# Causal attention: ScalarE copies Q and K of the next batch ahead of the exponentials of unit 0 instead of behind them

## Chip, cores and metric

The kernel runs on one core of one Trainium2 chip. The metric is the device time of one execution in microseconds (us), lower is better. Engines: TensorE (PE in the profile, its weight loads PEld), VectorE (DVE), ScalarE (ACT), GpSimd (POOL) and SyncE (SP).

## The reference

Two transformer-like blocks follow one another on x of 16 batches x 256 rows x 128 columns. The change is in the attention of the second block, which is causal and has 16 heads of 8 columns:

```python
q = split_heads(x @ Wq.T); k = split_heads(x @ Wk.T); v = split_heads(x @ Wv.T)
sim = jnp.einsum('bhid,bhjd->bhij', q, k) / math.sqrt(hd)
sim = jnp.where(causal_mask, neg, sim)
exp_sim = jnp.exp(sim - max(sim))
denom = jnp.sum(exp_sim, axis=-1, keepdims=True) + jnp.exp(denom_bias)
out = jnp.einsum('bhij,bhjd->bhid', exp_sim / denom, v)
return out.transpose(0, 2, 1, 3).reshape(b, n, d) @ Wo.T + bo
```

The result is multiplied with a gate and added to x. Before it lie a layer norm, a windowed attention, a mixture of eight experts, a second layer norm and a gating network; the change leaves them as they are.

## The kernel before

The program is written with one instruction stream for each engine. Nothing plans the order: each stream is written out by hand, and the engines wait for each other on counting semaphores. Every engine does its stream strictly in order, so an instruction that waits holds up all that stand behind it on its engine.

The causal attention is the last part of the kernel, from about 420 us to the end. It goes over the 16 batches n = 0 to 15. On each engine `each_late` calls `step(n, par, age, left)`: n = 0 to 3 written out, 4 to 13 as a loop of two steps a turn (an even and an odd n), 14 and 15 written out. `age` is n up to 3, `left` says how many batches are still to come (at most 2), `par` is n modulo 2 and picks one of two buffers.

The 256 query rows of a batch are eight blocks of 32 rows (j = 0 to 7). Block j needs 32 (j + 1) keys. The blocks are put into six units, u = 0 to 5: (5), (3, 0), (6), (2, 1), (4), (7). A unit's scores fill one of three PSUM slots (u modulo 3), and its exponentials one of three SBUF buffers (PR1; the third of them is called XNS in the trace, the other two PRS).

What one batch needs, in the names of the code:

- TensorE `qk` (line 753): Q and K of a batch into the PSUM bank psX. `v` (line 763): V into the same bank. `project` (line 814): the out-projection of batch n - 3, also into psX. `scores` (lines 779, 785): scores of a unit and the mask on its diagonal blocks. `values` (line 802): probabilities times V, and the row sums, in three portions after the scores of units 2, 3 and 4; they are those of batch n - 1.
- ScalarE `take_qk` (line 1027): one copy of Q and K of a batch from psX to qkT in SBUF, which counts `k_ready` up. `probs` (line 1038): exp(score - maximum), 4 instructions for a unit with one block and 8 for one with two. `spread` (line 1049): V into a block-diagonal layout. `keep_sums` (line 1056), `keep_out` (line 1062): results of `values` and `project` out of PSUM.
- VectorE `largest` (line 1314): the row maxima of a unit. `turn` (line 1325): transposes the exponentials of a unit, for the value matmuls. `invert` (lines 1334 to 1346): the four steps to the inverse of the row sums of batch n - 2, of which line 1338 adds the bias to the sums.
- GpSimd `widen` (lines 550, 552): from qkT the masked K (kz) and Q (qy) for the scores of the batch, after the wait for `k_ready`. After it in the stream: `stage`, a copy of x for the batch after next, `scale` of batch n - 2 and `finish` of batch n - 3.

In one step TensorE's order is: scores of unit 0, Q and K of batch n + 1, scores of units 1 and 2, the wait for `k_ready` of batch n + 1 (the projection overwrites the bank that the copy reads), projection of batch n - 3, values (which wait until all six units of batch n - 1 are turned), scores 3, values, scores 4, values, V of batch n + 1, scores 5. VectorE's order is: maximum of unit u, transpose of unit u - 2 (for u = 0 and 1 those of units 4 and 5 of batch n - 1), and one of the four steps of `invert` after each of the first four units. The scores of a unit wait until the exponentials have been taken from the slot three units back.

The wait of `take_qk` is for the matmuls of `qk`, and for the scores of the batch before last to be done with the buffer.

Of the kernel before, what the change touches and what calls it, by code (L numbers as in the profile page):

```python
# [152 lines left out]
def after(eng, sem, value):  # L153

    if isinstance(value, int) and value <= 0:
        return
    eng.wait_ge(sem, value)
# [15 lines left out]
def each_late(eng, step):  # L173


    for n in range(4):
        step(n, n % 2, n, 2)
    with eng.Fori(4, B - 3, 2) as n:
        step(n, 0, 3, 2)
        step(n + 1, 1, 3, 2)  # L180
    step(B - 2, 0, 3, 1)
    step(B - 1, 1, 3, 0)
# [40 lines left out]
def two_blocks(nc, d, out):  # L223
    ds = bass.ds
    with ExitStack() as ctx:
# [704 lines left out]
        def _(act):  # L930
# [88 lines left out]
            def causal():  # L1019
                A = L1  # L1020
                psO, psX = PS[3][:, 0, :], PS[3][:, 1, :]

                def take_qk(n, par):

                    act.wait_ge(A.qk_made, n + 1)
                    after(act, A.scores_made, A.U * n - A.U)
                    act.activation(qkT[:, par, :], psX[:, :], ACT.Copy).then_inc(A.k_ready, 1)  # L1027

                def probs(n, par, u):

                    slot = u % A.SLOTS
                    after(act, A.turned, A.U * n + u + 1 - A.SLOTS)
                    act.wait_ge(A.max_made, A.U * n + u + 1)
                    for j, at, kn in A.segments(u):
                        for i in (0, 1):
                            for g in (0, 1):
                                to, src = 2 * at + (2 * i + g) * kn, at + g * kn
                                last = act.activation(PR1[slot][:, to:to + kn], PS[slot][:, i, src:src + kn], ACT.Exp,  # L1038
                                                      bias=MX1[:, slot, j, i, g:g + 1])
                    last.then_inc(A.probs_made, 1)  # L1040

                def spread(n, par):

                    act.wait_ge(A.v_made, n + 1)
                    after(act, A.pv_made, n - 1)
                    for h in range(HG):
                        dst = Vbd[32 * h:32 * h + 32, par, :, :].rearrange("p k (g h d) -> p (k g) h d", h=HG, d=HD)
                        src = psX[32 * h:32 * h + 32, 0:S].rearrange("p (k d) -> p k d", d=HD)
                        v = act.activation(dst[:, :, h, :], src, ACT.Copy)
                    v.then_inc(A.v_ready, 1)  # L1050

                def keep_sums(n, par):

                    act.wait_ge(A.pv_made, n + 1)
                    after(act, A.o_ready, n - 1)
                    act.activation(OS[:, par, :], psO[:, :], ACT.Copy).then_inc(A.sums_kept, 1)

                def keep_out(n, par):

                    act.wait_ge(A.out_made, n + 1)  # L1060
                    after(act, A.biased, n - 1)
                    act.activation(TH[:, par, 0:2, :].rearrange("p t d -> p (t d)"), psX[:, 0:S], ACT.Copy
                                   ).then_inc(A.out_taken, 1)

                def step(n, par, age, left):
                    if age == 0:
                        take_qk(n, par)
                        spread(n, par)
                    for u in range(A.U):
                        probs(n, par, u)  # L1070
                        if u == 0 and left:
                            take_qk(n + 1, 1 - par)
                        if u == 2 and age == 3:
                            keep_out(n - 3, 1 - par)
                        if u == 4 and left:
                            spread(n + 1, 1 - par)
                        if u == 5 and age:
                            keep_sums(n - 1, 1 - par)
                    if not left:
                        keep_out(n - 2, par)  # L1080
                        keep_sums(n, par)
                        keep_out(n - 1, 1 - par)
                        keep_out(n, par)

                each_late(act, step)

            act.wait_ge(vbd_zeroed, 1)
# [414 lines left out]
```

## Time and profile before

| | |
|---|---|
| three timed runs | median 661.65 us (660.29 to 665.42) |
| profiled execution, own time | 665.04 us |
| its span | 663.2 us |
| busy share of the span | PE 79%, PEld 53%, DVE 69%, ACT 62%, POOL 32% |
| chain that ended last, by engine | PE 52%, DVE 24%, ACT 9%, issue 10%, POOL 2%, DMA 1% |
| granted TensorE clock, 531 to 545 us | 1.00 |
| busy in those 14 us | PE 12.39, PEld 8.17, DVE 12.51, ACT 12.13, POOL 6.27 us |

The span is the time between the first and the last instruction of the profiled execution; some 1.8 us of its own time lie around it. Busy shares are a mean over very different parts; the last two lines of the table are a stretch of about one batch in the middle of the causal attention. The chain is followed back from the last instruction, at each step to what released it.

### The profile page before, as it was taken

What the parts mean: (1) busy time and instruction counts of PE and PEld (TensorE: products, weight loads), DVE (VectorE), ACT (ScalarE), POOL (GpSimd) and SP (SyncE); (2) the same over time, 40 slices, a digit from 0 to 9 for tenths busy, and PEclk for the clock granted to TensorE, in tenths of its full rate; (3) what the DMA queues carried; (4) which work ended last, traced back from release to release, by engine and by line L of the source; (5) the groups of instructions that cost most, each with busy time, mean ns of one, the idle gap of its engine ahead of it and who ended that gap; (6) DMA issues with size and microseconds to landing.
All of it is one profiled execution on the core that took longest, in us unless ns stands there. A gap on an engine that the chain in (4) does not pass through costs nothing.

```text
span 663.2 us, 19670 instructions
## 1 busy us (share of the span) xinstructions
PE 521.8 (79%) x8000; PEld 351.7 (53%) x8000; DVE 454.4 (69%) x870; ACT 413.9 (62%) x1074; POOL 211.1 (32%) x242
## 2 busy tenths in 40 slices
PE   3988875988988788732789799678888998999872
PEld 3966654777777666521322232455556655666541
DVE  6698995112111799859457767498999889988980
ACT  3577751432433977523446656698888888888860
POOL 5247700000000678529200000322354543544323
PEclk9998997999999999965579989799999999999997
DMA  9421120132421121000214242000000000000000
GB/s 281 115 58 54 53 74 2 46 103 74 136 84 36 48 55 37 2 1 0 64 32 89 46 89 62 1 2 3 10 10 10 8 16 8 8 8 8 18 10 24
DMA packets 27466, 29.63 MB, mean 45 GB/s; under 512 B 4881, under 2 KB 19218, under 8 KB 27410
## 3 DMA queue, kind: packets, MB, share of 16 engines
q1 hardware_dynamic: 25362, 24.64, 13.9%
q0 software_dynamic: 2048, 4.20, 2.2%
q8 instruction: 40, 0.66, 0.4%
q14 instruction: 16, 0.13, 0.1%
HBM read 12.84 MB, written 9.70 MB: 34 GB/s over the span
## 4 chain that ended last, share of the span: by engine, by line
PE 52%; DVE 24%; issue 10%; ACT 9%; POOL 2%; DMA 1%; DVEq 0%; ACTq 0%; POOLq 0%
PE ps L802 11%; PE ps L871 7%; PE ps L779 6%; PE ps L892 5%; DVE BIG L1325 4%; DVE MX L1314 4%; PE ps L863 3%; PE ps L908 3%; DVE BIG L1280 3%; ACT BIG L1098 3%; PE ps L700 3%; PE ps L708 2%; PE ps L653 2%; PE ps L899 2%; PE ps L904 2%
## 5 line engine op out<-in xcount | busy, mean ns | idle before, releaser
L1314 DVE TENSOR_REDUCE MX<-ps 128x4 f32<-128x768 f32 (+7 forms) x128 | 92.1, 739 | 30.5 <-PE ps L785 30.5
L1038 ACT ACTIVATE PRS<-ps,MX 128x128 f32<-128x128 f32 (+5 forms) x384 | 102.5, 397 | 10.5 <-DVE MX L1314 9.7
L779 PE MATMUL ps<-kz,qy 64*128 64x320 f32 (+7 forms) x512 | 87.3, 448 | 8.5 <-ACT XNS L1038 4.8
L517 POOL DMA_INDIRECT BIG<-y_rows,SLOT x32 | 30.3, 946 | 146.5 <-DMA y_rows<-GATES 137.1
L550 POOL TENSOR_TENSOR kz<-qkT,cf 128x512 f32<-128x512 f32 x16 | 16.6, 1040 | 186.3 <-ACT qkT L1027 186.3
L1098 ACT ACTIVATE BIG<-ps,b 128x336 f32<-128x336 f32 x64 | 33.2, 541 | 55.9 <-PE ps L863 54.4
L1381 DVE TENSOR_TENSOR GATES<-ps,b 112x384 f32<-112x384 f32 x16 | 8.9, 558 | 83.0 <-PE ps L871 83.0
L802 PE MATMUL ps<-BIG,Vbd 128*32 128x256 f32 (+7 forms) x1024 | 55.4, 294 | 8.9 <-DVE BIG L1325 8.1
L1038 ACT ACTIVATE XNS<-ps,MX 128x224 f32<-128x224 f32 (+1 forms) x128 | 48.6, 464 | 20.9 <-DVE MX L1314 20.9
L1325 DVE STREAM_TRANSPOSE BIG<-PRS 128x768 f32<-128x768 f32 (+2 forms) x96 | 57.1, 621 | 0.0
L779 PEld LDWEIGHTS ps<-kz,qy 64*128 64x128 f32 x512 | 41.1, 189 | 29.6 <-issue 20.4
L802 PE MATMUL ps<-BIG,cf 128*32 128x256 f32 (+7 forms) x1024 | 52.7, 291 | 0.0
L985 ACT ACTIVATE PRS<-PRS 128x896 f32<-128x896 f32 (+1 forms) x32 | 32.2, 1006 | 30.5 <-DVE PRS L1272 30.1
L871 PE MATMUL ps<-BIG 128*112 128x128 f32 x384 | 43.9, 274 | 6.1 <-ACT BIG L1098 6.1
L871 PEld LDWEIGHTS ps<-BIG 128*112 128x112 f32 x384 | 42.3, 177 | 10.3 <-issue 5.3
L863 PE MATMUL ps<-BIG 128*128 128x336 f32 x128 | 39.5, 464 | 4.2 <-DVE BIG L1376 2.6
L1266 DVE TENSOR_REDUCE MX<-ps 128x16 f32<-128x1024 f32 x32 | 38.4, 1199 | 5.3 <-PE ps L688 4.8
L612 PE MATMUL ps<-cf,XNS 128*128 128x128 f32 x64 | 17.7, 433 | 30.4 <-DVE XNS L1173 30.4
L653 PE MATMUL ps<-w_out,oT 128*128 128x128 f32 x64 | 12.9, 330 | 34.6 <-DVE oT L1259 34.6
L802 PEld LDWEIGHTS ps<-BIG,Vbd 128*32 128x32 f32 x1024 | 27.1, 110 | 23.6 <-DVE BIG L1325 11.5
L508 POOL DMA_INDIRECT xin_rows<-XN,SLOT x32 | 31.4, 980 | 25.6 <-DVE SLOT L1237 16.2
L1272 DVE TENSOR_TENSOR PRS<-ps,MX 128x1024 f32<-128x1024 f32 x32 | 38.4, 1198 | 0.1
(158 smaller groups left out, 1162.6 us busy)
## 6 DMA issues: line engine op xcount, KB each, us to landing
BIG<-BIG SPq DMA_DIRECT2D x48, 128.0 KB, 2.3
BIG<-in_L_ffn_W_dram SPq DMA_DIRECT2D x16, 256.0 KB, 3.5
xin_rows<-zeros SPq DMA_DIRECT2D x1, 2688.0 KB
BIG<-xin_rows SPq DMA_DIRECT2D x8, 336.0 KB, 4.8
y_rows<-GATES SPq DMA_DIRECT2D x8, 336.0 KB, 2.9
X<-in_L_attn_x_dram SPq DMA_DIRECT2D x4, 512.0 KB, 6.4
out_dram<-OB SPq DMA_DIRECT2D x16, 128.0 KB, 1.8
b<-in_L_ffn_b_dram SPq DMA_DIRECT2D x1, 512.0 KB, 5.0
```

What stands on the lines that cost most here:

```text
L779: pe.matmul(both, q, kz[r:r + 64, par, :, 0:kn], start=(at == 0), stop=False, skip_group_check=True, tile_position=(r, 0))
L802: last = pe.matmul(psO[32 * g:32 * g + 32, part * S + q0:part * S + S], w, PT1[:, par, g, kb, q0:S], start=first and part == 0, stop=True, ...
L863: pe.matmul(PS[1 + (k % 4) // 2][:, k % 2, 0:C2], W1s[:, par, P * f:P * f + P], EBT[:, par, C2 * h:C2 * h + C2], start=True, stop=True).th ...
L871: t = pe.matmul(PS[3][0:ER, h, D * i:D * i + D], HT[:, f, at:at + ER], W2s[:, par, f, :], start=(f == 0), stop=(f == FC - 1))
L892: pe.matmul(PS[2 - 2 * p][:, s, :], cn_w1[:, :], U[:, 2 * p + s, :], start=True, stop=True).then_inc(f["h1"], 1)
L985: act.activation(part, part, ACT.Exp).then_inc(A.probs_made, 1)
L1038: last = act.activation(PR1[slot][:, to:to + kn], PS[slot][:, i, src:src + kn], ACT.Exp, bias=MX1[:, slot, j, i, g:g + 1])
L1098: act.activation(HT[:, f, C2 * h:C2 * h + C2], PS[1 + (k % 4) // 2][:, k % 2, 0:C2], ACT.Gelu, bias=b1[:, ds(FC * e + f, 1)]).then_inc(moe ...
L1266: dve.tensor_reduce(MX[:, u, :], PS[u][:, :, :].rearrange("p g (j k) -> p (g j) k", k=64), AX.X, ALU.max).then_inc(A.largest_found, 1)
L1272: dve.tensor_tensor(PR[:, u, :, :].rearrange("p g (j k) -> p (g j) k", k=64), PS[u][:, :, :].rearrange("p i (j k) -> p (i j) k", k=64), MX ...
L1314: a = dve.tensor_reduce(MX1[:, slot, j, :, :], PS[slot][:, :, at:at + 2 * kn].rearrange("p i (g k) -> p i g k", g=2), AX.X, ALU.max, negat ...
L1325: a = dve.transpose(PT1[:, par, :, 0:j + 1, 32 * j:32 * j + 32], PR1[slot][:, 2 * at:2 * at + 4 * kn].rearrange("p (g k q) -> p g k q", g= ...
```

## The change

In ScalarE's step of the causal attention the call of `take_qk` for the next batch is moved ahead of `probs` of unit 0. Nothing is added or taken away, and the other engines' streams stay the same.

```diff
                     for u in range(A.U):
-                        probs(n, par, u)
                         if u == 0 and left:
                             take_qk(n + 1, 1 - par)
+                        probs(n, par, u)
                         if u == 2 and age == 3:
                             keep_out(n - 3, 1 - par)
```

It acts in the steps 0 to 14; in step 15 there is no next batch.

## Rows read from the trace of the kernel before

**Rows 1.** chain that ended last, batches 8 and 9: start, us, what

```profile
536.18 0.71 PE ps L814 x4
536.90 1.51 PE ps L802 x32
...
549.26 1.23 DVE BIG L1325
550.54 1.51 PE ps L802 x32
```

**Rows 2.** waits from 430 us on: who for whom, total us, times, longest

```profile
PE ps L814 <- ACT qkT L1027: 15.0, 12, 1.4
```

**Rows 3.** timeline of VectorE, batch 8: start, us, what, idle before

```profile
530.90 1.23 DVE L1314 TENSOR_REDUCE MX<-ps 128x4 f32<-128x1024 f32 x1 [1.31 <-PE ps L785]
...
535.54 1.23 DVE L1325 STREAM_TRANSPOSE BIG<-XNS 128x1024 f32<-128x1024 f32 x1
...
536.69 0.52 DVE L1338 TENSOR_TENSOR RC<-DT,ebias 128x32 f32<-128x32 f32 x1
...
538.13 0.96 DVE L1325 STREAM_TRANSPOSE BIG<-PRS 128x768 f32<-128x768 f32 x1
```

**Rows 4.** timeline of TensorE, batch 8

```profile
531.54 1.13 PE L753 MATMUL ps<-xT,w_qkv 128*128 128x256 f32 x4
...
536.18 0.71 PE L814 MATMUL ps<-w_out,oT 128*128 128x128 f32 x4 [1.35 <-ACT qkT L1027]
...
543.41 1.13 PE L779 MATMUL ps<-kz,qy 64*128 64x512 f32 x4
```

**Rows 5.** timeline of ScalarE, batch 8

```profile
534.08 1.39 ACT L1038 ACTIVATE PRS<-ps,MX 128x192 f32<-128x192 f32 x4
535.29 0.66 ACT L1027 ACTIVATE qkT<-ps 128x512 f32<-128x512 f32 x1
...
535.77 1.93 ACT L1038 ACTIVATE PRS<-ps,MX 128x128 f32<-128x128 f32 x8
...
538.25 1.47 ACT L1038 ACTIVATE XNS<-ps,MX 128x224 f32<-128x224 f32 x4 [0.55 <-DVE MX L1314]
...
545.87 1.57 ACT L1038 ACTIVATE XNS<-ps,MX 128x256 f32<-128x256 f32 x4 [0.81 <-DVE MX L1314]
```

**Rows 6.** timeline of GpSimd, batch 8

```profile
536.12 1.04 POOL L550 TENSOR_TENSOR kz<-qkT,cf 128x512 f32<-128x512 f32 x1 [4.97 <-ACT qkT L1027]
...
537.12 1.89 POOL L552 TENSOR_TENSOR qy<-qkT,cf 128x1024 f32<-128x1024 f32 x1
```

**Rows 7.** timeline of VectorE, batch 15

```profile
632.37 0.17 DVE L1338 TENSOR_TENSOR RC<-DT,ebias 128x32 f32<-128x32 f32 x1
...
633.45 0.96 DVE L1325 STREAM_TRANSPOSE BIG<-PRS 128x768 f32<-128x768 f32 x1
```

**Rows 8.** timeline of ScalarE, TensorE and VectorE, batches 0 and 1

```profile
423.96 1.28 ACT L1038 ACT_TABLE_LOAD   x1
...
425.29 1.70 PE L753 MATMUL ps<-xT,w_qkv 128*128 128x256 f32 x4
...
426.46 1.36 ACT L1038 ACTIVATE PRS<-ps,MX 128x192 f32<-128x192 f32 x4 [1.22 <-DVE MX L1314]
...
427.69 0.61 ACT L1027 ACTIVATE qkT<-ps 128x512 f32<-128x512 f32 x1
...
429.53 1.86 ACT L1038 ACTIVATE PRS<-ps,MX 128x128 f32<-128x128 f32 x8 [1.23 <-DVE MX L1314]
...
437.12 1.10 PE L753 MATMUL ps<-xT,w_qkv 128*128 128x256 f32 x4 [1.52 <-ACT Vbd L1049]
...
439.12 0.89 DVE L1314 TENSOR_REDUCE MX<-ps 128x4 f32<-128x512 f32 x2 [0.52 <-PE ps L785]
```

**Rows 9.** timeline of ScalarE, start of the second windowed stretch

```profile
221.79 0.45 ACT L958 ACTIVATE xT<-XNT 128x256 f32<-128x256 f32 x1
222.26 1.28 ACT L985 ACT_TABLE_LOAD   x1
```

## The prediction, made before the changed kernel had run

> **What bounds the kernel now.** I read the chain of work that ended last first, in order of time and only over the causal attention (from about 420 us on), because the change touches nothing else. There the same pattern comes back for every batch [rows 1]: VectorE's transpose of unit 5, then TensorE's value matmuls, then scores, and again VectorE. The reader should see in it that in one batch the chain enters the value matmuls through the out-projection at line 814, in the next directly from the transpose at line 1325. So the chain does pass the copy that this change moves, but only just, and in every second batch.
>
> Then I read the waits of this stretch. TensorE waits 15.0 us in total, 12 times, for the copy of Q and K before the out-projection [rows 2]. That is 2.3% of the kernel and looks like the prize. The question is what comes last once this wait is gone, and the timelines of one batch answer it, engine by engine.
>
> VectorE [rows 3]: from the maximum of unit 5 at 530.90 to the transpose of unit 5, which ends at 535.54 + 1.23 = 536.77, it has no idle time at all. Ahead of that maximum, and so once in each batch, it is idle for 1.31 us and waits for TensorE. TensorE [rows 4]: after the scores of unit 2 it is idle 1.35 us for the copy, projects from 536.18, and starts the values at 536.90 [rows 1]; from there to the last scores of the batch, issued at 543.41 and 1.13 us long, it goes nearly without a pause. So one batch is a ring: 5.87 us of VectorE (530.90 to 536.77), a hand-over, 7.64 us of TensorE (536.90 to 544.54), a hand-over. The values wait for the transpose of unit 5 of the same batch (the wait on `turned`), whatever the out-projection did.
>
> **The loop: what the earlier copy gives back.** Each move in ScalarE's queue by rows [rows 5]. Before: exponentials of unit 0 from 534.08, copy from 535.29, unit 1 from 535.77. The exponentials of unit 0 cost 1.21 us from start to start, the copy 0.48. Exchanged: the copy runs at 534.08 and ends 0.66 us later at 534.74 instead of 535.95, unit 0 starts at 534.56, and unit 1 starts at 535.77 as before. The copy's input is there: TensorE's Q and K matmuls end at 531.54 + 1.13 = 532.67 [rows 4], 1.41 us before ScalarE asks. The exponentials of unit 0 end 0.48 us later, at 535.95, and their first reader is the transpose at 538.13 [rows 3], 2.2 us away; the scores that reuse the bank come behind the values of unit 2, which end at 536.90 + 1.51 = 538.41 [rows 1]. Cost: nothing; if that cover were gone, 0.48 us per batch.
>
> TensorE can then project at about 534.9 instead of 536.18 and be finished at 535.6. But the values still wait until 536.77. They start 0.05 us after the transpose in the odd batches (549.26 + 1.23 = 550.49, start 550.54 [rows 1]) and 0.13 us after it in the even ones (536.77, start 536.90), where the projection's end was what came last. The gain of the loop is this difference, 0.08 us, in the five even batches from 4 to 12, for which one row stands: 5 x 0.08 = 0.40 us. Of the 1.2 to 1.4 us per batch that the wait measures, all but this turns into a wait for VectorE's transpose. That is the step on which the forecast hangs.
>
> **GpSimd, moved too.** The copy releases two GpSimd operations, kz (1.04 us) and qy (1.89 us) [rows 6]. They start 1.21 us earlier: kz from 534.91 to 535.95, qy to 537.80. VectorE's small sum at 536.69 (line 1338, two operands in SBUF) is what they meet. It takes 0.52 us there and ends at 537.21, 0.05 us behind the end of kz [rows 3, 6]; in batch 15, where GpSimd has no kz and qy, the same instruction takes 0.17 us [rows 7]. After the change it arrives in the middle of qy. I bound it on both sides: 0.35 us faster if nothing holds it, 0.64 us slower if it waits for qy's end (537.85 against 537.21). I take the second, as the ends of the two instructions coincide so closely in the rows. The Trainium skill says this too (SBUF — State Buffer, "Who interferes with whom"): a VectorE instruction with two SBUF inputs and a GpSimd instruction that reads SBUF take a shared port in turn, held for a whole instruction. By that rule the stall is there, and the trace agrees with it.
>
> What is queued behind the sum: the maximum of unit 2, then everything up to the maximum of unit 5, which has 1.31 us of idle time ahead of it [rows 3]. ScalarE's unit 2 moves with it, from 538.25 to 538.89; its work from there to unit 5 at 545.87 includes 0.81 us of idle time before that [rows 5], so it also fits. The last scores need unit 2's exponentials at 543.41 and would have them at about 540.4. The sum lies behind the transpose of unit 5, not ahead of it, so the ring does not feel it. Price 0; a stall of more than 0.81 us could begin to move ScalarE, one of more than 1.31 us would move the ring.
>
> **The start: a table load changes its cover.** ScalarE loads its table for the exponential once in this part, at 423.96 for 1.28 us, in the idle time before the first exponentials; these start at 426.46, released by VectorE [rows 8]. The load stands directly ahead of the first exponential in ScalarE's program: at 222.26 it follows a plain copy that had needed none [rows 9]. With the change the first copy of Q and K (batch 1) stands between, so the load comes behind it. The copy can't start before the Q and K matmuls end at 425.29 + 1.70 = 426.99 [rows 8], say 427.03, and takes 0.61 us. Load from 427.66 to 428.94. Exponentials of unit 0 from 428.95, and 1.23 us later, at 430.18, unit 1, which started at 429.53 before [rows 8]. Of 2.5 us delay for unit 0, 0.65 us is left for unit 1; the rest falls into ScalarE's 1.23 us wait for the maximum and into the exchange itself. From there ScalarE is the bound: it has no idle time until the spread of V of batch 1, TensorE waits 1.52 us for that at 437.12, and VectorE waits 0.52 us for TensorE at 439.12, just before the transpose that starts the ring [rows 8]. So the 0.65 us are handed through. Bounds: 0 if the load is somehow still taken in the idle time, 1.28 + 0.65 = 1.93 us if nothing absorbs it.
>
> The Trainium skill (ScalarE: Activation LUTs, "What ACT_TABLE_LOAD costs") adds some 1.38 us of drain to each load. By that the start would lose 2.03 us in place of 0.65. The row speaks against it: the instruction after the load starts as the load ends.
>
> **The sum.** The profiled execution took 665.04 us (span 663.2). 665.04 - 0.40 + 0.65 + 0 = 665.29 us, 0.25 us more. The three timed runs have a median of 661.65 us, 3.4 us below the profiled one. Put on the median: 661.9 us.
>
> **Rivals.**
> 1. The wait counts in full. If the values could start when the projection ends, the 15.0 us [rows 2] would go: 661.65 + 0.65 - 15.0 = 647.3 us. For it: the chain does run through line 814. Against it: the transpose's end at 536.77, in every batch 0.05 to 0.13 us before the values. Chance 0.04.
> 2. The load stays hidden. Then only the loop counts, 661.65 - 0.40 = 661.25 us. Chance 0.08; no different in a measurement.
> 3. Slower: the shared use that slows the sum also catches VectorE's one-input instructions. The transpose of unit 5, wanted at 535.54, would meet the moved kz, and wait until 535.95: 0.41 us on the ring in 14 batches, 5.7 us, 667.6 us. If it also had to let qy pass, it would start at 537.80, 2.26 us later, 14 times: 31.6 us, 693.5 us. It decides from the first 0.05 us, as there is no slack ahead of this transpose. Against it: the transpose of unit 0 begins at 538.13 in the midst of qy and takes 0.96 us [rows 3], what 768 elements take without GpSimd too [rows 7]. Chance 0.05, of which 0.02 for the small price.
> 4. The change doesn't do what it says: ScalarE reaches the copy before TensorE has made Q and K, and the wait moves onto the exponentials. The 1.41 us lead [rows 4] speaks against it in the loop; in batch 0 it is true [rows 8] and priced above. In the loop such a wait would have to be over 2.2 us a batch, the cover of unit 0's exponentials, before it cost anything; below that the time is 661.9 us again. Chance 0.02.
>
> **How the numbers follow.** The forecast has 0.81. About 1% (6.6 us) is what a measurement of this kernel can tell from no change. The range: the low end takes the load as hidden and the low side of the runs (660.29 against 661.65), 661.25 - 1.4, and a little of rival 1, so 659.3; the high end takes the upper bound of the start, 661.65 - 0.40 + 1.93 = 663.2, and part of the upper spread of the runs (3.8 us) with a little of rival 3, so 665.5. Faster by over 1%: rival 1, 0.04. Slower by over 1%: the large price of rival 3, 0.03, and 0.02 for what I don't see. Within: 0.91.
>
> **What the profile after would show.** TensorE's waits for the copy before line 814 are gone, and a wait of similar size (about 1.2 us, from batch 4 on) for the transpose at line 1325 stands before the values. Batches 13.64 us apart in all pairs, where the even ones are now 0.08 us later than that [rows 1]. VectorE's sum at line 1338 at about 1.1 us instead of 0.5, its idle time before the maximum of unit 5 smaller by about 0.6. The table load at about 427.7 and unit 1 of batch 0 at about 430.2. Wrong if the transpose of unit 5 moves against the maximum of unit 5 ahead of it (5.87 us today), or if scores of unit 3 or 5 begin to wait for exponentials.

## The result and the profile after

The changed kernel took 670.18 us (median of five runs, 666.18 to 672.88) against 662.58 us before (660.29 to 666.30): ratio 1.0096, 95% interval 1.0050 to 1.0142. That is slower, and outside the forecast range. Two later comparisons gave 1.0025 (0.9988 to 1.0062, 12 runs) and 1.0047 (1.0013 to 1.0082, 12 runs). So the change costs somewhere between 0.2 and 1%; one of the three ratios is not clear of 1, and the first is the highest. Executions more than 1.5% above the fastest of their kernel are left out of the ratios; the trace of the run e5 below is from one, and is only used beside e1's, which shows the same.

The profiled execution of the changed kernel is almost the same as before: 666.18 us with a span of 664.4 us, 1.2 us more than before. It is the fastest of the five changed executions; of the four that took 670.14 to 672.88 us there is no trace. Of the 1.2 us, 0.78 us lie ahead of the causal part (its first copy starts at 421.39 against 420.61), where nothing was changed. The waits of the causal part, in the columns of [rows 2]:

```profile
PE ps L802 <- DVE BIG L1325: 23.8, 16, 3.6
```

TensorE's matmuls of line 814 no longer wait for the copy (its weight loads there still do, for 2.8 us in total). It now waits 23.8 us for the transposes instead, where it waited 8.1 us before. The wait has moved, as forecast. Batch 8, VectorE, TensorE, ScalarE and GpSimd, one fence each, to be laid beside [rows 3 to 6]:

```profile
532.20 1.22 DVE L1314 TENSOR_REDUCE MX<-ps 128x4 f32<-128x1024 f32 x1 [1.01 <-PE ps L785]
...
536.85 1.22 DVE L1325 STREAM_TRANSPOSE BIG<-XNS 128x1024 f32<-128x1024 f32 x1
537.99 1.11 DVE L1338 TENSOR_TENSOR RC<-DT,ebias 128x32 f32<-128x32 f32 x1
...
545.90 1.23 DVE L1314 TENSOR_REDUCE MX<-ps 128x4 f32<-128x1024 f32 x1 [1.08 <-PE ps L785]
```

```profile
536.22 0.71 PE L814 MATMUL ps<-w_out,oT 128*128 128x128 f32 x4
...
538.20 0.64 PE L802 MATMUL ps<-BIG,Vbd 128*32 128x256 f32 x8 [1.27 <-DVE BIG L1325]
...
551.83 0.64 PE L802 MATMUL ps<-BIG,Vbd 128*32 128x256 f32 x8 [1.36 <-DVE BIG L1325]
```

```profile
535.37 0.62 ACT L1027 ACTIVATE qkT<-ps 128x512 f32<-128x512 f32 x1
535.85 3.13 ACT L1038 ACTIVATE PRS<-ps,MX 128x192 f32<-128x192 f32 x12
```

```profile
536.17 1.04 POOL L550 TENSOR_TENSOR kz<-qkT,cf 128x512 f32<-128x512 f32 x1 [3.13 <-PE ps L785]
537.16 1.89 POOL L552 TENSOR_TENSOR qy<-qkT,cf 128x1024 f32<-128x1024 f32 x1
```

Three things are to be seen. From the maximum of unit 5 to the end of its transpose it is 538.07 - 532.20 = 5.87 us, as before. The projection is finished at 536.93, the transpose at 538.07, and only then come the values: 1.27 us of TensorE idle. And the small sum at line 1338 takes 1.11 us instead of 0.52 and ends at 539.10, 0.05 us behind qy; the idle time of VectorE before the next maximum of unit 5 shrank from 1.31 to 1.08 us, and the 0.18 us that it had before unit 4's maximum (at 541.46 before) are gone.

The start, ScalarE and TensorE, against [rows 8]:

```profile
421.39 0.60 ACT L1027 ACTIVATE qkT<-ps 128x512 f32<-128x512 f32 x1 [0.59 <-PE ps L753]
...
426.07 1.76 PE L753 MATMUL ps<-xT,w_qkv 128*128 128x256 f32 x4
...
427.87 0.60 ACT L1027 ACTIVATE qkT<-ps 128x512 f32<-128x512 f32 x1 [3.14 <-PE ps L753]
428.48 1.28 ACT L1038 ACT_TABLE_LOAD   x1
...
429.78 3.10 ACT L1038 ACTIVATE PRS<-ps,MX 128x192 f32<-128x192 f32 x12
...
442.53 0.64 PE L802 MATMUL ps<-BIG,Vbd 128*32 128x256 f32 x8 [1.27 <-DVE BIG L1325]
```

The table load stands behind the copy, as forecast, and the exponentials begin as it ends. So this trace explains half a microsecond, and the medians differ by 7.6. That was the question for the experiments.

### The profile page after: what moved, and what is told of

Its sections match the earlier page's. It is cut to its first block, busy times and chain, and to the rows that moved or that the text cites. A ratio compares the mean times of both kernels' runs of the same rounds, so it can differ in the third digit from the quotient of the medians.

```text
span 664.4 us, 19670 instructions
## 1 busy us (share of the span) xinstructions
PE 523.8 (79%) x8000; PEld 353.1 (53%) x8000; DVE 460.3 (69%) x870; ACT 411.7 (62%) x1074; POOL 211.2 (32%) x242
## 4 chain that ended last, share of the span: by engine, by line
PE 52%; DVE 26%; issue 11%; ACT 8%; POOL 2%; DMA 1%; DVEq 0%; POOLq 0%; ACTq 0%
PE ps L802 11%; PE ps L871 7%; PE ps L779 6%; DVE BIG L1325 6%; PE ps L892 5%; DVE MX L1314 4%; PE ps L863 3%; PE ps L908 3%; DVE BIG L1280 3%; ACT BIG L1098 3%; PE ps L700 3%; PE ps L708 2%; PE ps L653 2%; PE ps L899 2%; PE ps L904 2%
## 5 line engine op out<-in xcount | busy, mean ns | idle before, releaser
L1038 ACT ACTIVATE PRS<-ps,MX 128x128 f32<-128x128 f32 (+5 forms) x384 | 99.7, 401 | 4.0 <-DVE MX L1314 2.5
L802 PE MATMUL ps<-BIG,Vbd 128*32 128x256 f32 (+7 forms) x1024 | 55.5, 295 | 23.8 <-DVE BIG L1325 23.8
L612 PE MATMUL ps<-cf,XNS 128*128 128x128 f32 x64 | 17.7, 433 | 30.4 <-DVE XNS L1173 30.4
```

The costliest lines, as they stand in the source:

```text
L802: last = pe.matmul(psO[32 * g:32 * g + 32, part * S + q0:part * S + S], w, PT1[:, par, g, kb, q0:S], start=first and part == 0, stop=True, ...
```

## Experiments

To compare traces I cut the causal part into three pieces that don't depend on what lies ahead: the **start**, from the first copy (line 1027) to the first values (line 802, first group of eight with Vbd); the **loop**, from there to the values of step 15; the **tail**, from there to the end of the span. Before: 441.21 - 420.61 = 20.60, 632.50 - 441.21 = 191.29, 663.2 - 632.50 = 30.7 us. After: 21.14, 191.26, 30.6 us.

**1. Again, and part by part.** Unchanged copies of both kernels, and two that take the new order in one place only:

```diff
-                        if u == 0 and left:
+                        if age > 0 and u == 0 and left:      # e3; e4 has age == 0
                             take_qk(n + 1, 1 - par)
                         probs(n, par, u)
+                        if not (age > 0) and u == 0 and left:
+                            take_qk(n + 1, 1 - par)
```

> The changed kernel once more, to see how much of the 7.6 us between the medians comes back on another occasion. Theory S (the change costs only what its trace shows): the causal part is 0.5 us longer from its first copy to the first values, its batches keep 13.64 and 13.71 us, and the rest of the timed difference is the TensorE clock in parts ahead of the change: 0.5 to 1.5 us over the kernel before, ratio 1.001 to 1.002. Rival C (the new order lowers the TensorE clock in most executions, only not in the one that was profiled): again 6 to 8 us, ratio about 1.010, with a mean granted clock of about 0.92 against 0.93.

Measured: 1.0025 (0.9988 to 1.0062), mean clock 0.928 in 12 runs against 0.931 in 35 of before. Neither theory: the first and largest figure didn't come back, but the trace of this run isn't the first one's either. Its start took 23.19 us and its tail 34.4 us; the loop had its 191.28 us. 5 of the 12 runs had a clock of 0.925 or less, of the 35 of before 6.

> The kernel before against itself, as a measure of what five rounds can tell. Both theories: ratio 1.000, within 0.4% either way. If it comes out 0.6% or more from 1, the 1.0096 of the change says little.

Measured: 0.9997 (0.9961 to 1.0033). Two sets of runs of one kernel don't differ.

> Only steps 1 to 14 have the new order, batch 0 keeps the old one, so the table load stays in its idle time. Theory S: the sum on VectorE is still held to the end of qy (1.1 us in place of 0.5), the batches keep 13.64 and 13.71 us, the time is that of before within 0.2 us. Rival C in the form that the loop lowers the clock: slower by 5 to 7 us here.

Measured: 0.9986 (0.9955 to 1.0017), start 20.59, loop 191.28, tail 30.7 us, the sum at 1.1 us. None of its 12 runs had a clock of 0.925 or less. The new order in the loop costs nothing and gains nothing, longer sum included.

> Only batch 0 has the new order, steps 1 to 14 the old one. Theory S: 0.5 us more than before, all between the first copy and the first values, and the sum on VectorE at 0.5 us again. Rival C in the form that the start lowers the clock (the first exponentials come 2.5 us later, TensorE is idle for longer just where its clock is at half already): slower by 5 to 7 us here, with the clock under 0.92.

Measured: 1.0010 (0.9969 to 1.0051), start 21.31, loop 191.27, tail 30.4 us. Theory S in the trace; 4 of 12 runs had a clock of 0.925 or less. So in the traces what the change costs comes from batch 0. The ratios of e3 and e4 don't show it by themselves, as their intervals overlap and both hold 1.

**2. The table load and VectorE's part of the ring.** e5 is the changed kernel again. e6 adds behind the first `spread` an exponential of one column, whose result isn't used. e7 (old order) and e8 (new order) shift VectorE's steps of the inverse sums:

```diff
+                        act.activation(warm[:, :], zeros[:, 0:1], ACT.Exp)         # e6
...
-                        if u < 4 and age >= 2:                                      # e7, e8
-                            invert(n - 2, par, u)
+                        if 1 <= u < 5 and age >= 2:
+                            invert(n - 2, par, u - 1)
```

> The changed kernel a third time. The loop took the same 191.3 us from the first to the last values in all six traces so far, the start 0.5 us more in the new order, and the time of a run falls as its mean granted clock rises (correlation -0.83 to -0.98). Theory S: ratio 1.001 to 1.003 here. If the first comparison's 1.0096 was more than the clock of that occasion, it comes back at 1.006 or more.

Measured: 1.0047 (1.0013 to 1.0082), so between the two; 8 of 12 runs with a clock of 0.925 or less, where the 33 of before had 8. The trace is like e1's: start 23.26, loop 191.27, tail 34.3 us.

> The changed kernel with one more exponential, of a single zero per partition, behind the first spread of V, so that the table load falls into the idle time ahead of the first copy of batch 1. Its result is not used. Theory T (the load behind the copy costs the 0.5 us): first copy to first values back at 20.6 us from 21.1. Rival (it is the exchange of the copy and the exponentials itself): still 21.0 or more. The loop stays at 191.3 us.

Measured: 0.9992 (0.9957 to 1.0027), start 21.42, loop 191.27, tail 30.5 us. By the expectation as written, the rival. But TensorE's clock in this start was at half, unlike the first trace, and the start must be compared at the same clock. The traces show two kinds of start, told apart by the first scores (line 779, four matmuls), here of the changed kernel's first trace, of e1 and then of e6 (one line lower in its text):

```profile
425.19 0.92 PE L779 MATMUL ps<-kz,qy 64*128 64x384 f32 x4 [2.07 <-POOL qy L552]
```

```profile
420.05 1.65 PE L779 MATMUL ps<-kz,qy 64*128 64x384 f32 x4 [2.07 <-POOL qy L552]
...
423.79 0.60 ACT L1027 ACTIVATE qkT<-ps 128x512 f32<-128x512 f32 x1 [4.22 <-PE ps L753]
424.41 1.28 ACT L1038 ACT_TABLE_LOAD   x1
...
425.70 3.10 ACT L1038 ACTIVATE PRS<-ps,MX 128x192 f32<-128x192 f32 x12
```

```profile
424.51 1.28 ACT L1071 ACT_TABLE_LOAD   x1
424.96 1.65 PE L780 MATMUL ps<-kz,qy 64*128 64x384 f32 x4 [2.08 <-POOL qy L553]
...
428.70 0.60 ACT L1028 ACTIVATE qkT<-ps 128x512 f32<-128x512 f32 x1 [2.70 <-PE ps L754]
429.20 1.35 ACT L1039 ACTIVATE PRS<-ps,MX 128x192 f32<-128x192 f32 x4
```

At the high level the four matmuls take 0.92 us, at half 1.65. Then the Q and K matmuls of batch 1 end late too, ScalarE's copy starts 7.55 us behind the first copy instead of 6.4 to 6.6, and the table load is still to come. The two kinds differ only in the microseconds in between: in the first trace of before the granted clock is 0.50 from 419 to 422 us, 1.00 from 423 to 425, where the first scores fall (424.41), and 0.50 again from 426 to 429; in e16 it is 0.50 from 419 to 428.5.

Against the trace of e5, with the same half clock, e6 is 1.8 us shorter in the start and 3.8 us in the tail; its start is that of the kernel before at half clock (21.42 in e16 below). The timed runs say the same: on this occasion the two kernels differ only in the place of the table load (and one small exponential), and e5's median is 667.76 us, e6's 663.73; the ratios to before are 1.0047 and 0.9992; 8 of 12 runs have a clock of 0.925 or less with the load behind the copy, 2 of 12 with it ahead. So the load's place is what the change costs, and the exchange of the copy and the exponentials by itself costs nothing that shows.

> The order of before, but VectorE's four steps of the inverse sums stand one unit later each, so that the transpose of the sums (0.40 us, 0.32 from start to start) goes from ahead of the transpose of unit 5 to behind it. Theory V (the ring of VectorE and TensorE sets the batch, the wait for the copy lies just under it): the transpose of unit 5 ends 0.3 us earlier, but TensorE still projects only after the copy, so the batches go from 13.64 and 13.71 to 13.6 to 13.7, and 191.3 us to at most 0.5 us less. If the copy had no part in it, the batches would get 0.3 us shorter here too.

Measured: 0.9982 (0.9947 to 1.0017). Its batches are 13.62 and 13.44 us apart in turn. From the first to the eleventh values it is 135.21 us against 136.68 before, 0.15 us a batch, where I had expected at most 0.5 us over the whole loop, 0.04 a batch. The loop as a whole has 190.64 us, with one fall of the clock in it (0.50 at 587 to 589 us). So the path through the copy lies 0.15 us a batch under the ring, more than I had thought. TensorE in this trace, then VectorE:

```profile
532.14 0.71 PE L814 MATMUL ps<-w_out,oT 128*128 128x128 f32 x4 [1.34 <-ACT qkT L1027]
...
532.78 0.64 PE L802 MATMUL ps<-BIG,Vbd 128*32 128x256 f32 x8
```

```profile
531.19 1.22 DVE L1325 STREAM_TRANSPOSE BIG<-XNS 128x1024 f32<-128x1024 f32 x1
```

The transpose is done at 532.41, but the values come at 532.78, right behind a projection that has waited for the copy. Here the copy is what came last.

> The order of the changed kernel with the same shift of the inverse sums by one unit. Theory V: nothing but VectorE's transpose holds the values here, so each batch gets 0.3 us shorter, 13.3 us, and the stretch from the first to the last values about 187.3 us in place of 191.3: 4 us faster than before. Rival (something else is just as late, ScalarE's exponentials of unit 5 or the sum on VectorE): less than 0.1 us a batch.

Measured: 0.9908 (0.9868 to 0.9949); loop 186.76 us, 13.34 us a batch. Theory V: 0.32 us a batch, all of what was taken from VectorE's part, which is now 534.56 + 1.23 - 530.24 = 5.55 us. VectorE, then TensorE:

```profile
530.24 1.23 DVE L1314 TENSOR_REDUCE MX<-ps 128x4 f32<-128x1024 f32 x1 [0.98 <-PE ps L785]
...
534.56 1.23 DVE L1325 STREAM_TRANSPOSE BIG<-XNS 128x1024 f32<-128x1024 f32 x1
```

```profile
535.91 0.64 PE L802 MATMUL ps<-BIG,Vbd 128*32 128x256 f32 x8 [0.95 <-DVE BIG L1325]
```

Old order: half of it. This is the gain for which the new order clears the way. Start 23.17, tail 32.4 us: e8 too was traced in a half-clock start.

**3. Combined, and a suspected cost enlarged.** e9 is e3 with the shifted sums, e10 is e6 with them; e11 is e9 with one more move; e12 is the changed kernel with three table loads behind the copy in place of one:

```diff
+                        if u == 1 and age:                    # e11, ahead of largest(n, par, u)
+                            turn(n - 1, 1 - par, A.U - 1)
...
+                        if u == 0 and age == 0:               # e12, behind take_qk
+                            act.activation(warm[:, 0:1], zeros[:, 0:1], ACT.Exp)
+                            act.activation(warm[:, 1:2], zeros[:, 1:2], ACT.Gelu)
```

> New order in steps 1 to 14 only, batch 0 as before, and the inverse sums one unit later. Theory V with a start that costs nothing: first copy to first values 20.6 us, first to last values 186.8 us as in e8, so 4.5 us less than before: ratio 0.993, or lower. Theory K (batch 0's order, not the loop's, brings the extra stretches of half TensorE clock): mean clock about 0.933 as in e3, and no run of the clock under 0.925. Rival (the loop's order brings them): clock and spread as in the changed kernel.

Measured: 0.9957 (0.9929 to 0.9986), start 21.39 (half clock at the first scores), loop 186.73, tail 30.7 us. The loop is as forecast, the ratio a little above the 0.993 expected. The clock wasn't as forecast: mean 0.930, 3 of 12 runs under 0.925. So theory K in its strict form (batch 0 alone) falls; the old order in batch 0 sees a half-clock start too.

> New order in all steps, the table load forced ahead of the first copy of batch 1, and the inverse sums one unit later. Loop as in e8, 186.8 us. Theory T: the start is 20.6 to 21.4 us, so 3.7 to 4.5 us less than before, ratio 0.993 to 0.995, and the same as e9. Rival (the late first exponentials and not the load cost time): 1 us or more behind e9.

Measured: 0.9894 (0.9858 to 0.9931, 6 runs), start 20.72 with the high clock, loop 186.70 us. At this clock the new order had 21.14 us with the load behind the copy and the old one 20.60. So the load is 0.4 of the 0.5 us, and what is left is no more than the old-order starts at this clock differ among themselves (20.59 to 20.73). And e10 isn't behind e9 (2.5 us ahead in the median; their intervals overlap). Its ratio is below the 0.993 to 0.995 expected; its tail of 29.1 us has one fall of the clock fewer than the others.

> Like e9, and VectorE transposes unit 5 of the batch before ahead of the maximum of unit 1. VectorE's part of the ring gets 0.8 us shorter, ScalarE has to wait longer for the maximum of unit 1. Theory V with ScalarE's 12.1 us of work a batch as the next bound: batches of 12.8 to 13.1 us in place of 13.3, 3 to 7 us more gained over the loop. Rival (the late maximum pushes ScalarE's unit 5 back by as much): no shorter than e9.

Measured: 0.9738 (0.9700 to 0.9776, 6 runs), 648.13 us. Start 19.41, loop 175.59 us: 12.54 us a batch, below the range I gave; ScalarE did not become the bound. It is faster than both kernels, and 1.8% below e9 (659.78 us), from which it differs in this one move. VectorE, then TensorE:

```profile
523.30 1.23 DVE L1316 TENSOR_REDUCE MX<-ps 128x4 f32<-128x1024 f32 x1 [0.83 <-PE ps L785]
...
526.85 1.20 DVE L1327 STREAM_TRANSPOSE BIG<-XNS 128x1024 f32<-128x1024 f32 x1
...
535.89 1.22 DVE L1316 TENSOR_REDUCE MX<-ps 128x4 f32<-128x1024 f32 x1 [0.91 <-PE ps L785]
```

```profile
527.33 0.71 PE L814 MATMUL ps<-w_out,oT 128*128 128x128 f32 x4
...
528.18 0.64 PE L802 MATMUL ps<-BIG,Vbd 128*32 128x256 f32 x8
```

From the maximum to the end of the transpose it is now 4.75 us instead of 5.87, or 5.55 in e9; these last 0.80 us are also what a batch gets shorter (13.34 to 12.54). The projection and the transpose finish together (528.04 and 528.05). The maximum of unit 1, which had stood between, has more slack than the transpose. Whether the same move would gain as much in the old order was not tried.

> The changed kernel with a one-column exponential and a one-column gelu (results not used) between the first copy of batch 1 and the first exponentials, which makes three table loads there in place of one: 2 x 1.28 us and about 0.5 us for the two small instructions more. Theory T (what stands on ScalarE there is handed through to the first values one for one): first copy to first values 21.1 + 3.1 = 24.2 us in an execution with the clock as in the first profile. If the start had slack, less than 1.5 us more.

Measured: start 24.62 us at the high clock, 3.48 us more than with one load (expected 3.1), loop 191.27, tail 30.6 us. The exponentials of unit 0 start 3.00 us later behind the first copy than in e15 (11.35 against 8.35), so that much was added, and it is handed through. The other 0.48 us go with a further fall of the clock: it is 0.50 from 428 to 434 us, some 12 us behind the first copy, after 3 us in which TensorE was busy for only 0.59 (424.2 to 427.4). So in a high-clock start too a delay of this size brings a further fall, and yet the tail is as always, though these first values are the latest of all.

**4. Four more traces.**

> Changed kernel, one more trace. If the split holds: clock high at the first scores (0.92 us for four matmuls) goes with a start of 21.1 to 21.3 us and a tail of 30.6 us; clock at half (1.65 us) with 23.2 us and a tail of 32 to 34.5 us. If it was chance, the two don't go together.

> Kernel before, one more trace. If the split holds: start of 20.6 to 20.7 us with the clock high at the first scores, 21.4 us with it at half, and a tail of 30.7 us in both. If a half clock there brings the further falls in the old order too, the tail is 32 us or more.

> As for the other look at the changed kernel: start and tail either 21.1 to 21.3 and 30.6 us, or 23.2 and 32 to 34.5 us.

> As for the other look at the kernel before: start 20.6 to 20.7 or 21.4 us, tail 30.7 us.

Measured, with the other traces that can be compared (us):

| batch 0 | clock at first scores | traces | start | tail |
|---|---|---|---|---|
| old order | high | before, e2, e3, e7, e14 | 20.60, 20.73, 20.59, 20.60, 20.65 | 30.7 in all |
| old order | half | e9, e16 | 21.39, 21.42 | 30.7, 30.5 |
| new, load behind copy | high | after, e4, e13, e15 | 21.14, 21.31, 21.11, 21.13 | 30.4 to 30.6 |
| new, load behind copy | half | e1, e5, e8 | 23.19, 23.26, 23.17 | 34.4, 34.3, 32.4 |
| new, load ahead | high | e10 | 20.72 | 29.1 |
| new, load ahead | half | e6 | 21.42 | 30.5 |
| new, three loads behind copy | high | e12 | 24.62 | 30.6 |
| old order, transpose moved | high | e11 | 19.41 | 30.7 |

e7 to e11 have the shifted sums. No trace breaks the split of the starts. The granted clock (last but two of the columns) around the start, in batch 1 and in batch 15, for e1 and then for the kernel before in e16, both with the half clock at the first scores:

```profile
416.00:424.00 8.00, 5.24 (x77) 3.15 (x78) 1.41 (x2) 2.30 (x6) 2.89 (x2) 0.50 0.00 1
432.00:440.00 8.00, 5.96 (x40) 3.45 (x44) 5.80 (x9) 7.22 (x25) 3.23 (x3) 0.79 0.00 0
628.00:638.00 10.00, 8.70 (x96) 5.09 (x98) 6.93 (x15) 6.84 (x26) 0.88 (x2) 0.66 0.01 2
```

```profile
420.00:428.00 8.00, 5.24 (x77) 3.03 (x78) 1.51 (x2) 4.40 (x10) 2.89 (x2) 0.50 0.00 1
436.00:444.00 8.00, 5.31 (x70) 3.41 (x66) 6.85 (x10) 7.76 (x27) 3.04 (x3) 1.00 0.01 2
628.00:638.00 10.00, 7.22 (x116) 4.75 (x118) 9.62 (x19) 8.43 (x30) 0.41 (x1) 1.00 0.05 15
```

Both are at half clock through their first scores. Only the new order falls again in batch 1, to 0.79, and in batch 15, to 0.66, each time with a stretch at half clock. (In every trace the clock falls at the end too; in e16 the first such fall is at 644 us, some 10 us later than this one, counted from the first copy.) What the fall in batch 1 costs can be read from TensorE's rows of e1 and then of e16, where the Q and K matmuls of batch 2 and the scores behind them are the same work:

```profile
434.36 1.36 PE L753 MATMUL ps<-xT,w_qkv 128*128 128x256 f32 x4 [1.38 <-ACT Vbd L1049]
...
435.65 1.54 PE L779 MATMUL ps<-kz,qy 64*128 64x256 f32 x8
```

```profile
437.70 1.10 PE L753 MATMUL ps<-xT,w_qkv 128*128 128x256 f32 x4 [1.42 <-ACT Vbd L1049]
...
438.73 0.87 PE L779 MATMUL ps<-kz,qy 64*128 64x256 f32 x8
```

Counted from the first copy, e1 begins this work 0.8 us later than e16 and loses 0.9 us more in it. Against the old order at the same clock e1 is 1.8 us longer in the start and 3.9 us in the tail, 5.7 us together (e8's tail 1.6 us against e9's); with the high clock the change costs 0.5 us. So by the traces the change costs between 0.5 and 5.7 us of some 663, a ratio between 1.0008 and 1.0086. The second and third comparison lie inside; the first one's 1.0096 lies just above the upper end and well inside its own interval. In the traces 1 start of 4 was at half clock on the occasion of e1 to e4, 3 of 4 on that of e5 to e8, and 2 of 8 on that of e9 to e16. Whether this share is what moved the ratio from one occasion to the next is not shown, as the timed runs have no traces. The mean clock of a run is a weak sign of it: e15 has 0.924 with a high start and a common tail, and the part ahead of the first copy, which the change doesn't touch, takes 415.6 to 422.5 us in the 18 traces.

## Why the prediction was wrong

**The wait turns into the wait for the transpose: right.** The 12 waits of [rows 2] are gone, the values wait for line 1325, and the ring keeps 5.87 us on VectorE. e8 and e7 show it as an experiment: 0.32 us taken from the transpose come through in full in the new order, 0.15 in the old.

**Loop gain 5 x 0.08 = 0.40 us: wrong, it is 0.** I read the 0.13 us between transpose and values in the even steps as the end of the projection. After the change the projection ends 1.14 us ahead of the transpose and the 0.13 us are still there (538.07 to 538.20), as they are in the even steps from 4 to 12 of all the traces in the new order, while the other steps have 0.06. So they belong to the even step itself, for a reason that no run shows. That the projection ended within 0.01 us of the values was coincidence. The batches stay 13.63 and 13.71 us apart, where 13.64 in all pairs was forecast.

**The sum on VectorE: right.** 1.11 us, 0.05 us behind qy, against 1.1 forecast, and e3's loop of 191.28 us shows that it costs nothing. The Trainium skill's rule (SBUF — State Buffer, "Who interferes with whom") holds here in its exact size: held for one whole GpSimd instruction. Shifted by one unit, where it no longer meets kz or qy, the sum takes 0.17 us in e8. The idle time before unit 5's maximum shrank by 0.23 us and not 0.6; 0.18 us came out of the idle time before unit 4's maximum, and the rest out of gaps too short to be listed.

**The start, +0.65 us: the right mechanism, and sized for one state of the clock.** With the high clock unit 1 of batch 0 starts 0.69 us later behind the first copy than before (9.61 against 8.92 us), where 0.65 was forecast, and the first values 0.5 us later (21.14 against 20.60). With the half clock unit 1 starts 0.8 us later (10.69 in e1 against 9.86 in e16), but the first values 1.8 us. The missing microsecond is the fall of the clock in batch 1, which the prediction had at nothing. The drain of 1.38 us that the Trainium skill adds to a load (ScalarE: Activation LUTs, "What ACT_TABLE_LOAD costs") doesn't show: in e1 the load ends at 425.69 and the exponential starts at 425.70.

**The step that failed** is the sum, 665.04 - 0.40 + 0.65 + 0, with its range. Its start term of 0.65 us is 0.5 us in a high-clock start and 1.8 us in a half-clock start, and a term for TensorE's clock is missing, which measured up to another 3.9 us in the tail. The sum took the kernel's TensorE clock as given by the one trace, and my rows already said that this start has the clock in question: the Q and K matmuls took 1.70 us there [rows 8] and 1.13 us in the loop [rows 4]. I priced the late exponentials in ScalarE's time alone. In the half-clock starts of the new order the clock falls twice more, once in batch 1 and once 195 us later in the tail. None of the rivals had it. The base of the sum was small too: it is the median of three runs, 661.65 us, where the kernel before had medians of 664.36, 665.43 and 664.22 us on the three later occasions, the middle one all but at the upper end of the range, 665.5, without any change.

What stays open: the first difference of 7.6 us, of which at most 5.7 are accounted for, and which no trace of a slow execution of that occasion can settle. Open in part is why the clock falls again in batch 1. Ahead of that fall TensorE is busy for 6.1 of 10 us in e1 (425 to 435), against 6.7 in e16 (429 to 439), where the clock stays up, and e12 has still less TensorE work and an earlier fall. So the late exponentials leave TensorE short of work ahead of the fall, which fits as the reason and isn't shown to be it. Open is why it falls in batch 15. In the traces that goes together with a half-clock start and the load behind the copy (3 of 3: e1, e5, e8). Half-clock starts without the late load don't have it (0 of 3: e6, e9, e16), and neither has the late load with the high clock, not even in e12, whose start is the longest and has a further fall in it. e7 fell once at 587 us with neither. No experiment moved the fall in the tail by itself. Open as well is what decides between the two clocks at the first scores; nothing of the change has run by then.

## What to carry to other kernels

Before a wait is taken away, look for the next arrival at the same instruction; a wait of 1.35 us with another one 0.1 us behind it is worth 0.1 us or nothing. What such a change does do is clear the way: here a smaller step (e8's, 0.32 us a batch) came through in full, where the old order lost half of it (e7), and the new order with two further moves is 2.6% faster than the kernel before (e11), 1.8% of it by the last move, the transpose ahead of a maximum with slack. And when a copy is moved ahead of the first exponential in ScalarE's order, the table load ends up behind the copy, out of its idle place: a one-column call in the old place keeps it there (e6).

## What the runs showed of the hardware

One and the same instruction stream runs its first scores with TensorE's clock at its high level (2.4 GHz, granted 1.00) in some executions and at half (1.2 GHz, granted 0.50) in others: four matmuls in 0.92 or 1.65 us. With the half clock, first exponentials 2.8 us later and second ones 0.8 us later behind the first copy (9.46 and 10.69 in e1, 6.62 and 9.86 in e16) went with 5.7 us more. Over the runs of the kernel before, time and mean granted clock go together (correlation -0.89 in 35 runs, -0.97 in 33), and most of its spread of 8.6 and 14.0 us goes with the clock. A trace of one execution can't price a change near such a place; several traces of each kernel could.
